# Gate/up and down of a conditioned FFN as seven-product block multiplications, with all tokens through each weight chunk once

**Profile.** The page is one execution under the profiler, slowest core; times in us unless marked ns, Lnnn a source line. Parts: engine busy times, 40 slices in busy tenths (PEclk is TensorE's granted clock), DMA queues, the critical chain, the costliest instruction groups (busy, mean ns, idle before and its releaser), DMA issues.

```text
span 228.9 us, 2951 instructions
## 1 busy us (share of the span) xinstructions
PE 219.8 (96%) x1008; PEld 181.6 (79%) x1008; DVE 121.0 (53%) x123; ACT 76.2 (33%) x104; POOL 104.7 (46%) x61
## 2 busy tenths in 40 slices
PE   6699999799999999999999999999999999999994
PEld 4488889688888888888787888888888888888882
DVE  1546742945466576777756451646336525624334
ACT  4412313546454563563322223313212321321210
POOL 2231840743934934934956011766257337536200
PEclk9799999999999999999999999999999999999999
DMA  4999956055246246341060029143421430310004
GB/s 136 350 359 419 351 183 222 3 183 185 92 145 220 93 147 215 96 140 46 9 238 30 0 83 330 17 147 117 137 81 57 137 135 6 134 46 0 3 0 183
DMA packets 14889, 31.33 MB, mean 137 GB/s; under 512 B 1440, under 2 KB 5536, under 8 KB 14880
## 3 DMA queue, kind: packets, MB, share of 16 engines
q1 hardware_dynamic: 14880, 31.20, 40.2%
HBM read 29.10 MB, written 2.10 MB: 136 GB/s over the span
## 4 chain that ended last, share of the span: by engine, by line
PE 76%; DVE 9%; issue 5%; ACT 4%; DMA 2%; POOL 2%; SPq 1%; DVEq 0%; ACTq 0%; POOLq 0%
PE bank L543 14%; PE bank L535 14%; PE bank L539 14%; PE y_ps L563 7%; PE y_ps L564 6%; PE y_ps L550 6%; DVE act_hi L409 3%; DMA w<-w_dram 2%; DVE mask L377 2%; PE bank L498 2%; PE bank L497 2%; PE bank L513 2%; PE bank L511 2%; PE bank L512 2%; DVE act L407 2%
## 5 line engine op out<-in xcount | busy, mean ns | idle before, releaser
L227 POOL TENSOR_TENSOR gu_lo<-gu_raw,gu_hi 128x1024 fp32r<-128x1024 f32 x22 | 54.8, 2491 | 62.9 <-ACT gu_hi L289 62.9
L407 DVE TENSOR_TENSOR act<-silu,bank 128x512 f32<-128x512 f32 x22 | 15.1, 687 | 74.3 <-ACT silu L299 74.3
L543 PE MATMUL bank<-hT_hi,gu_lo 128*128 128x512 f32 (+1 forms) x192 | 48.0, 372 | 0.2 <-POOL gu_lo L227 0.2
L535 PE MATMUL bank<-hT_hi,gu_hi 128*128 128x512 f32 (+1 forms) x192 | 48.0, 372 | 0.0
L539 PE MATMUL bank<-hT_lo,gu_hi 128*128 128x512 f32 (+1 forms) x192 | 47.9, 371 | 0.0
L411 DVE TENSOR_TENSOR act_lo<-act,act_hi 128x512 fp32r<-128x512 f32 x22 | 44.9, 2042 | 0.8
L232 POOL TENSOR_TENSOR d_lo<-d_raw,d_hi 128x512 fp32r<-128x512 f32 x22 | 34.5, 1571 | 19.7 <-ACT d_hi L293 19.7
L543 PEld LDWEIGHTS bank<-hT_hi,gu_lo 128*128 128x128 f32 x192 | 34.4, 188 | 6.8 <-POOL gu_lo L227 0.7
L535 PEld LDWEIGHTS bank<-hT_hi,gu_hi 128*128 128x128 f32 x192 | 34.6, 188 | 6.4
L539 PEld LDWEIGHTS bank<-hT_lo,gu_hi 128*128 128x128 f32 x192 | 34.4, 188 | 6.2
L563 PE MATMUL y_ps<-act_lo,d_hi 128*128 128x512 f32 x88 | 34.3, 390 | 1.5 <-DVE act_lo L411 1.5
(11 more groups left out here) (65 smaller groups left out, 167.1 us busy)
## 6 DMA issues: line engine op xcount, KB each, us to landing
gu_raw<-gate_up_dram SPq DMA_DIRECT2D x22, 512.0 KB, 4.0
mask<-mask_dram SPq DMA_DIRECT2D x16, 512.0 KB, 6.0
d_raw<-down_dram SPq DMA_DIRECT2D x22, 256.0 KB, 2.6
xT<-xT_dram SPq DMA_DIRECT2D x8, 256.0 KB, 8.1
yT_dram<-y_sb SPq DMA_DIRECT2D x8, 256.0 KB, 2.3
w<-w_dram SPq DMA_DIRECT2D x4, 256.0 KB, 5.7
bias<-b_dram SPq DMA_DIRECT2D x1, 256.0 KB, 9.0
coeff<-coeff_dram SPq DMA_DIRECT2D x1, 4.0 KB, 8.6
```

Source lines behind the costliest of these rows:

```text
L227: nc.gpsimd.tensor_tensor(gu_lo[:, r, :, :], gu_raw[:, r, :, :], gu_hi[:, r, :, :].bitcast(f32), ALU.subtract).then_inc(s_gulo, 1)
L407: nc.vector.tensor_tensor(act[:, :], silu[:, :], up_ps[r][:, :], ALU.mult).then_inc(s_act, 1)
L535: nc.tensor.matmul(out, gu_hi[:, r, k, at], hT_hi[:, k, tokens], start=(k == 0), stop=False)
L543: last = nc.tensor.matmul(out, gu_lo[:, r, k, at], hT_hi[:, k, tokens], start=False, stop=(k == KT - 1))
```

**Starting point.**

| | before |
|---|---|
| time, median of 3 (us) | 230.91 (229.9 to 231.65) |
| span of the profiled execution (us) | 228.9 |
| TensorE matmuls: busy, count | 219.8 us (96%), 1008 |
| VectorE busy | 121.0 us (53%) |
| ScalarE busy | 76.2 us (33%) |
| GpSimd busy | 104.7 us (46%) |
| read from and written to HBM | 29.10 MB, 2.10 MB |
| granted TensorE clock, mean | 0.993 of full speed |

**Computes.**

```
# x [8,128,512], mask [8,512,512] of 0/1, W [512,512], W_gate/W_up [1376,512], W_down [512,1376], all f32
h = einsum('bsi,oi->bso', x, W) + b
sign = 2 * mask - 1
h = h + einsum('bsi,bio->bso', x, sign) * coeff[:, None, None]
t = h.reshape(-1, 512)
y = (silu(t @ W_gate.T) * (t @ W_up.T)) @ W_down.T
out = x + y.reshape(x.shape)
```

**Change tried.** Gate/up is a 2x2 block product: rows gate and up, inner dimension in two halves of 256, columns the tokens of batches 0-3 (A) and 4-7 (B). It is formed by seven products (Winograd's form of Strassen) in place of eight, with sums of weights on GpSimd (`weight_sums`) and sums of tokens on VectorE (`t_sums`). For each chunk of F, p1 and p2 give gate of the A tokens; they run while batches 4-7 are projected. The five other products per chunk follow in a stage of their own. Between products, ScalarE and VectorE copy and add banks of PSUM (`seed`, `take_u2`, `take_u4`, `up_a`, `up_b`). All activations stay in SBUF, and down follows as its own stage: seven products over five pairs of chunks, and the 11th chunk in the plain way. Low parts of operands are formed as before. For batches 4-7, the low part of half of each matrix is subtracted on VectorE (`m_low(b, 0)`) and half on GpSimd (`m_low(b, 1)`); w - c is now on GpSimd too. Operands of several stages share SBUF addresses. The diff, cut to its core:

```diff
...
+            def less_c(b):
+                for i in range(2):
+                    if b > BH:
+                        pool.wait_ge(s_m[i], b - BH)
+                    nc.gpsimd.tensor_scalar(w_minus_c[:, i, :, :], w[:, 2 * i:2 * i + 2, :], neg_c[:, b:b + 1], None,
+                                            ALU.add).then_inc(s_wc[i], 1)
+            def m_low(b, i):
+                pool.wait_ge(s_mhi[i], b - BH + 1)
+                ks = slice(2 * i, 2 * i + 2)
+                nc.gpsimd.tensor_tensor(m_lo[b % 2][:, ks, :], mask[:, b % 2, ks, :].bitcast(f32),
+                                        m_hi[b % 2][:, ks, :].bitcast(f32), ALU.subtract).then_inc(s_mdone[i], 1)
...
+            def weight_sums(c):
+                r = s_raw[c % 2]
+                pool.wait_ge(s_raw_in[c % 2], 16 * (c // 2 + 1))
+                nc.gpsimd.tensor_tensor(r[:, 4, :, :], r[:, 2, :, :], r[:, 3, :, :], ALU.add).then_inc(s_s, 1)
+                nc.gpsimd.tensor_tensor(r[:, 6, :, :], r[:, 0, :, :], r[:, 2, :, :], ALU.subtract).then_inc(s_s, 1)
+                pool.wait_ge(s_s, 4 * c + 1)
+                nc.gpsimd.tensor_tensor(r[:, 5, :, :], r[:, 4, :, :], r[:, 0, :, :], ALU.subtract).then_inc(s_s, 1)
+                pool.wait_ge(s_s, 4 * c + 3)
+                nc.gpsimd.tensor_tensor(r[:, 7, :, :], r[:, 1, :, :], r[:, 5, :, :], ALU.subtract).then_inc(s_s, 1)
...
+            less_c(BH)
+            for b in range(BH, B):
+                if b + 1 < B:
+                    less_c(b + 1)
+                m_low(b, 1)
+            for c in range(C):
+                weight_sums(c)
...
+            def keep_p1(c):
+                a.wait_ge(s_p1, c + 1)
...
+                nc.scalar.copy(act[:, c, 1, :], gate_ps(c)[:, :]).then_inc(s_p1c, 1)
+            def silu_a(c):
+                a.wait_ge(s_p2, c + 1)
+                nc.scalar.activation(act[:, c, 0, :], gate_ps(c)[:, :], ACT.Silu).then_inc(s_silu_a, 1)
...
+            for b in range(BH + 1, B):
+                c = 2 * (b - BH) + 1
+                split_x(b)
+                gate_hi(c + 1)
+                keep_p1(c)
+                take_hT(b - 1)
+                silu_a(c - 1)
+                m_high(b, 0)
+                keep_p1(c + 1)
+                gate_hi(c + 2)
+                t_high(b - 1)
+                silu_a(c)
+                m_high(b, 1)
...
+            for c in range(C):
+                if c > 0:
+                    gate_b(c - 1)
+                if c + 1 < C:
+                    seed(c + 1)
+                take_u2(c)
+                if 2 <= c + 1 < C:
+                    weights_hi(c + 1)
+                if c >= 1 and c % 2 == 1:
+                    af0_hi(c // 2)
+                take_u4(c)
...
+            def t_sums(b):
+                n = 4 * (b - BH)
+                b11, b21 = raw_a[:, 0:2, tokens(b)], raw_a[:, 2:4, tokens(b)]
+                v.wait_ge(s_hTraw, b + 1)
+                nc.vector.tensor_tensor(t_raw[:, T3, :, :], t_raw[:, B22, :, :], t_raw[:, T1, :, :],
+                                        ALU.subtract).then_inc(s_t, 1)
+                v.wait_ge(s_t, n + 1)
+                nc.vector.tensor_tensor(t_raw[:, T1, :, :], t_raw[:, T1, :, :], b11, ALU.subtract).then_inc(s_t, 1)
+                v.wait_ge(s_t, n + 2)
+                nc.vector.tensor_tensor(t_raw[:, T2, :, :], t_raw[:, B22, :, :], t_raw[:, T1, :, :],
+                                        ALU.subtract).then_inc(s_t, 1)
+                v.wait_ge(s_t, n + 3)
+                nc.vector.tensor_tensor(t_raw[:, T4, :, :], b21, t_raw[:, T2, :, :], ALU.subtract).then_inc(s_t, 1)
+            def t_low(b):
+                v.wait_ge(s_thi, b - BH + 1)
+                nc.vector.tensor_tensor(ft_lo[:, :, :, tokens(b)], t_raw[:, :, :, :],
+                                        ft_hi[:, :, :, tokens(b)].bitcast(f32), ALU.subtract).then_inc(s_tlo, 1)
+            def weights_lo(c):
+                v.wait_ge(s_shi, c + 1)
+                nc.vector.tensor_tensor(w5_lo[:, c % 2, :, :, :], s_raw[c % 2][:, 3:8, :, :],
+                                        w5_hi[:, c % 2, :, :, :].bitcast(f32), ALU.subtract).then_inc(s_slo, 1)
+            def up_a(c):
+                v.wait_ge(s_u2, c + 1)
+                v.wait_ge(s_p7, c + 1)
+                if c >= 2:
+                    v.wait_ge(s_act_a, c - 1)
+                else:
+                    v.wait_ge(s_hsb, B)
+                nc.vector.tensor_tensor(c_ps[c % 2][:, :], e_ps[c % 2][:, :], u2[:, :], ALU.add).then_inc(s_cu, 1)
...
+            for b in range(BH + 1, B):
+                c = 2 * (b - BH) + 1
+                make_m(b, 0)
+                split_x(b)
+                gate_lo(c + 1)
+                evacuate_h(b - 1)
+                make_m(b, 1)
+                t_sums(b - 1)
+                m_low(b, 0)
+                gate_lo(c + 2)
+                t_low(b - 1)
...
+            for c in range(C):
+                if c > 0:
+                    act_b(c - 1)
+                if c >= 2 and c % 2 == 0:
+                    af0_low_t1(c // 2 - 1)
+                    t3(c // 2 - 1)
+                up_a(c)
+                if 2 <= c + 1 < C:
+                    weights_lo(c + 1)
+                if c == C - 2:
+                    v.wait_ge(s_dfhi, 1)
+                    nc.vector.tensor_tensor(df_lo[0][:, :, :, :], d_quad(0, 0), df_hi[0][:, :, :, :].bitcast(f32),
+                                            ALU.subtract).then_inc(s_dflo, 1)
+                up_b(c)
+                act_a(c)
...
+            def gate(c, n, first, cols=every):
+                out = gate_ps(c)[:, cols]
+                ks = (2 * n, 2 * n + 1)
+                for k in ks:
+                    mm(out, g_hi[:, c % 3, k, :], fa_hi[:, k, cols], start=(first and k == 0))
+                for k in ks:
+                    mm(out, g_hi[:, c % 3, k, :], fa_lo[:, k, cols])
+                pe.wait_ge(s_glo, c + 1)
+                for k in ks:
+                    last = mm(out, g_lo[:, c % 3, k, :], fa_hi[:, k, cols])
+                return last
+            def p1(c):
+                pe.wait_ge(s_ghi, c + 1)
+                if c >= 4:
+                    pe.wait_ge(s_silu_a, c - 3)
+                elif c >= 2:
+                    pe.wait_ge(s_hb, c + 1)
+                gate(c, 0, True).then_inc(s_p1, 1)
+            def p2(c):
+                pe.wait_ge(s_p1c, c + 1)
+                gate(c, 1, False).then_inc(s_p2, 1)
+            def p1_early(c):
+                pe.wait_ge(s_ghi, c + 1)
+                pe.wait_ge(s_hb, c + 1)
+                pe.wait_ge(s_hThi, 2)
+                pe.wait_ge(s_hTlo, 2)
+                gate(c, 0, True, early)
+            def p1_late(c):
+                pe.wait_ge(s_hThi, BH)
+                pe.wait_ge(s_hTlo, BH)
+                gate(c, 0, False, late).then_inc(s_p1, 1)
+            def product(c, out, a, t, first=False, hi_ready=None, lo_ready=None):
+                r = c % 2
+                for k in range(2):
+                    mm(out[:, :], w5_hi[:, r, a, k, :], ft_hi[:, t, k, :], start=(first and k == 0))
+                for k in range(2):
+                    mm(out[:, :], w5_hi[:, r, a, k, :], ft_lo[:, t, k, :])
+                if a == S2:
+                    pe.wait_ge(s_slo, c + 1)
+                for k in range(2):
+                    last = mm(out[:, :], w5_lo[:, r, a, k, :], ft_hi[:, t, k, :])
+                return last
...
+            for b in range(BH, B):
+                c = 2 * (b - BH) + 3
+                project(b)
+                p1(c)
+                transpose_h(b)
+                p2(c - 1)
+                p1(c + 1)
+                p2(c)
+            p2(10)
+            pe.wait_ge(s_thi, BH)
+            pe.wait_ge(s_tlo, BH)
+            for c in range(C):
+                r = c % 2
+                pe.wait_ge(s_shi, c + 1)
+                pe.wait_ge(s_seed, c + 1)
+                product(c, b_ps[r], S2, T2).then_inc(s_p6, 1)
+                if c < 2:
+                    pe.wait_ge(s_hTraw, B)
                 else:
+                    pe.wait_ge(s_c22, c - 1)
+                product(c, e_ps[r], S3, T3, first=True).then_inc(s_p7, 1)
+                pe.wait_ge(s_u2, c + 1)
+                product(c, b_ps[r], S1, T1).then_inc(s_p5, 1)
+                pe.wait_ge(s_cu, c + 1)
+                product(c, c_ps[r], A22, T4).then_inc(s_p4, 1)
+                pe.wait_ge(s_u4, c + 1)
+                product(c, b_ps[r], S4, B22).then_inc(s_p3, 1)
+            def down(n, i, out, first=False):
+                s = n % 2
+                for p in range(NP):
+                    mm(out[:, :], df_hi[s][:, p, i, :], af_hi[s][:, p, :], start=(first and p == 0))
+                if n > 0:
+                    pe.wait_ge(s_aflo, n)
+                for p in range(NP):
+                    mm(out[:, :], df_hi[s][:, p, i, :], af_lo[s][:, p, :])
+                pe.wait_ge(s_dflo, n + 1)
+                for p in range(NP):
```

(159 more changed lines are left out.)

726 lines of the change are left out of this document (387 added, 339 removed).

**Estimate beforehand.** The prediction took TensorE to bound the kernel before, and VectorE the stage of batches 4-7 after. Its sum was 230.9 - 21.3 + 8 + 3 + 2 = 222.6 us, say 222, 80% range 211 to 235.

**Effect.** Change in run time: +5.1%.

The change made the kernel slower: 243.63 us (median of 4, 241.2 to 245.25) against 230.61 us, a ratio of 1.0506 with a 95% interval of 1.0432 to 1.058 (230.61 us is the median with a fourth execution beside the three of the table above). Executions that took over 1.5% longer than the fastest of their kernel, such as the one of 245.25 us, are left out of the ratios. The forecast was 222 us.

The account below looks back on a forecast made before the run.

Parts of the forecast that it names:

- matmuls are removed at 0.222 us each: Gate/up and down: 96 fewer matmuls on TensorE, 21.3 us saved, all on the path.
- the stage of batches 4-7 costs 8 us more than its matmuls: Projection of batches 4-7: VectorE bounds it at 10 to 11 us a batch against TensorE's 8.4, adding 8 us.
- VectorE is held up by GpSimd: Batches 4-7: a VectorE SBUF copy meeting a long GpSimd subtract takes 2.44 us; GpSimd's low parts take 2.4 us.
- the five-product stage costs 3 us more: Five-product stage: 6.7 us of TensorE a chunk, VectorE 5 to 6.5; waits for copies add 3 us over 11 chunks.
- hand-overs and down cost 2 us: Between stages and in down, whose operands are split just ahead of use: about 2 us added.
- the stall while the first batches are finished stays as it was: While the first batches are finished: the short stall, TensorE busy 0.52 of 2 us, stays.
- The strongest way to the other side: Five-product stage: VectorE locked behind GpSimd, 8.5 us a chunk, +17 us, about 239 us; slower by over 1%: chance 0.22.

**Why the prediction was wrong.**

The main cause of the measured 243.6 us is that TensorE, which saved 22 us of work, stood waiting or ran at its lower clock for 35 us more, at hand-overs between engines. The largest single one that a run isolates is the half of the low parts that went to GpSimd: with that half put back on VectorE, and nothing else changed, the kernel took 236.6 us, 7.0 us less than 243.6. In the profiled executions 5.3 us of this are the stage of batches 4-7 (52.6 to 47.3 us), about two fifths of the 13.0 us by which the change is slower; nearly all the rest lies ahead of batch 4, where the two programs are the same.

Point by point:

- That matmuls are removed at 0.222 us each, 21.3 us in all, and that all of it lies on the path: right. By the rates of the trace after, TensorE's work is 195 us against 217.
- That the stage of batches 4-7 costs 8 us more than its matmuls, because VectorE would be its limit at 10 to 11 us a batch: this step failed, in size and in mechanism. The stage is 52.6 us long and holds 36.5 us of TensorE's work, a loss of 16 us. The prediction counted each engine's work and took the largest. VectorE's amount came out much as counted, 44.9 us busy or 11.2 a batch, but the stage took 13.1 us a batch. What counts is the order in which the work is handed on: TensorE's last matmul of a turn, a silu and a rounding on ScalarE (1.5 us), the subtract on GpSimd (3.4 us, of which 1.0 us it is held up beside a matrix build on VectorE), and only then the rest of the next projection. GpSimd's price (2.4 us) stood in the prediction, but as company for VectorE and not as a link of the chain. With the low part put back VectorE has four subtracts more, and the stage was 5.3 us shorter. With four of VectorE's subtracts left out instead (4.8 us, in a kernel whose high parts also come earlier), the stretch from the first to the last projection was no shorter (34.4 against 33.7 us), and the whole stage 2.3 us shorter (46.9 against 49.2), so that VectorE's work then counts for a part.
- That VectorE is held up by GpSimd: the mechanism is there (a subtract of 0.69 us took 2.84), but by the chain of waits off the path in this stage. The prediction put GpSimd's work at 2.4 us a batch and left out w - c, two operations of 3.2 us a batch on the mean. That cost little: with six of these eight operations left out, 19 us of them, the kernel took 242.3 us, and with the low part on VectorE as well 236.1 us against 236.6. Putting the low part back also ended the hold (0.68 us again, three times), and no run separates the two; that the chain and not the hold is what counts rests on TensorE's waits, 5.8 us for the low part and 1.8 us ahead of the transposes, which need VectorE.
- That the five-product stage costs 3 us more: mis-sized; it lost 11.7 us. In every second chunk the sum for the fourth product stands behind three operations that prepare down. With the sum ahead of them the kernel took 240.9 us and the stage 83.8 us instead of 86.4. Then GpSimd's two sums of 3.4 and 3.2 us, which hold VectorE, cost TensorE a wait of 5.1 us in the tenth chunk.
- That hand-overs and down cost 2 us, and that the stall while the first batches are finished stays as it was: too little. The stretch ahead of batch 4 loses 14.2 us, where the corresponding stretch before, up to 43.9 us, lost some 7.7 us: TensorE waits 2.0 us for the low part of the last of the first tokens and runs from about 31 to 41 us mostly at 1.2 GHz. In eight of ten profiles with the same program up to there the stretch was 1.7 to 2.9 us shorter, so the loss there is 11.3 to 12.5 us. Down and the end lose 4.7 us.
- The clock had no term. Its mean fell from 0.993 to 0.965, up to 6.9 us. The Trainium skill, "TensorE: Matmul & The Clock Gate", section "What's actually happening", says that "the default state is throttled, and activity releases the throttle"; the trace agrees, as each of the five low stretches follows a gap (for one, TensorE idle for 3.5 us up to 179.8 us, and six matmuls from 181.5 us in 2.56 us instead of 1.36). Not every gap is followed by one: behind a gap of 1.5 us at about 30 us the clock fell here, and in the kernel with the low part put back it stayed at 1.00 up to 35 us.
- The strongest way to the other side was put as VectorE locked behind GpSimd in every chunk of the five-product stage, 239 us. The side was right, the place was not: chunks there take 7.9 us on the mean, not 8.5. TensorE has one long wait there, 3.5 us in the last chunk, and ahead of it two of VectorE's operations are lengthened beside GpSimd's sums (1.48 to 3.14 us and 0.69 to 2.52); the four waits in the chunks before are 0.8 to 1.0 us each.

What stays open: with the low parts on VectorE, ScalarE's high parts early and the fourth product's sum first, the kernel is still 1.3% slower than before (ratio 1.0129, 1.0081 to 1.0178). Of three further edits, GpSimd's sums moved later made the five products 6.7 us shorter and down 6.2 us longer, as another operation of VectorE was held up there. Less of VectorE's work (part of it left out) and the bias addition earlier shortened the stage of batches 4-7 by 2.3 and 3.4 us in the profiled executions, and the shortest time of any, 232.86 us with the bias addition earlier, is still above the kernel before (230.7 us). That no order of these programs makes the seven products pay is therefore not shown, only that none of those tried does.

**What to carry to other kernels.**

Before work is moved to an idle engine, ask where its result is due and not how busy the engine is: an operation that is the last link between one matmul and the next costs its whole length, and GpSimd takes about twice as long for it as VectorE (2.39 against 1.23 us where neither holds up the other). When matmuls are removed from a kernel in which TensorE is busy all the time, the other engines' latencies that the matmuls covered come to light, and the gaps lower the clock on top; count the chain from matmul to matmul through every in-order program, not the sum for each engine. A wait taken away is only won when the next hand-over behind it has slack. And compare by stage: here a stretch with the same program in it differed by up to 2.9 us from one profile to the next.

**What the runs showed of the hardware.**

GpSimd's add of a per-partition scalar to 128x1024 f32 (w - c) takes 2.85 to 3.81 us (median 2.98), while its tensor_scalar with two constants on as many int32 elements takes 1.05 us (VectorE's of the same shape 0.96 us), and ScalarE did the same w - c in 1.15 us before. The Trainium skill, "GPSIMD Engine Reference", section "4.1 Engine selection", calls one-input operations on GpSimd "roughly line-rate"; the 1.05 us fits that, w - c does not, and the measurement decides.

VectorE's additions that read PSUM were not held up by GpSimd: in the kernel after, the eleven additions `up_b` take 0.68 to 0.69 us each, and in the kernel with GpSimd's sums late, the one at 161.12 us took 0.68 us, in the middle of a GpSimd sum (159.97 to 164.02 us), while the product of two SBUF operands right after it took 2.19 us in place of 0.69:

```profile
159.97 4.05 POOL L302 TENSOR_TENSOR ds<-d_raw 128x1280 f32<-128x1280 f32 x1 [7.29 <-DVE w_lo L591]
...
161.12 0.68 DVE L606 TENSOR_TENSOR c<-q,u 128x512 f32<-128x512 f32 x1
...
162.38 2.19 DVE L616 TENSOR_TENSOR act<-silu_b,c 128x512 f32<-128x512 f32 x1
```
